# Vision tower with routed experts: embedding weights in eight pieces, attention weights on ScalarE's queue, and a threshold search that keeps one value in PSUM

**Profile.** The page is one execution under the profiler, slowest core; times in us unless marked ns, Lnnn a source line. Parts: engine busy times, 40 slices in busy tenths (PEclk is TensorE's granted clock), DMA queues, the critical chain, the costliest instruction groups (busy, mean ns, idle before and its releaser), DMA issues. The chain is left out here.

```text
span 1957.5 us, 64821 instructions
## 1 busy us (share of the span) xinstructions
PE 1651.1 (84%) x19502; PEld 1277.4 (65%) x19503; DVE 1490.8 (76%) x4064; ACT 1274.8 (65%) x2404; POOL 1369.7 (70%) x2435
## 2 busy tenths in 40 slices
PE   3469999999999999999999999997311499999998
PEld 3346767676767676766676666665211398999997
DVE  4568888888888888888888888887259666666664
ACT  0137777777777777777777777775223377777775
POOL 4246777778777878777777777773467377777775
PEclk9679999999999999999999999998555699999999
DMA  6022232323232222222222222210134111111110
GB/s 144 19 46 62 53 75 52 72 52 72 55 69 56 68 57 67 57 67 58 66 59 65 60 64 61 63 47 14 56 100 143 34 59 55 55 54 50 54 55 22
DMA packets 129935, 119.33 MB, mean 61 GB/s; under 512 B 11311, under 2 KB 123734, under 8 KB 129754
## 3 DMA queue, kind: packets, MB, share of 16 engines
q1 hardware_dynamic: 117490, 97.36, 21.2%
q0 software_dynamic: 12384, 21.21, 3.0%
HBM read 87.40 MB, written 35.59 MB: 63 GB/s over the span
## 5 line engine op out<-in xcount | busy, mean ns | idle before, releaser
L970 DVE TENSOR_REDUCE mx<-ps 128x4 f32<-128x788 f32 x384 | 374.5, 975 | 32.6 <-PE ps L755 19.2
L499 ACT ACTIVATE pt<-ps 128x788 f32<-128x788 f32 x384 | 318.2, 829 | 86.8 <-PE ps L675 86.6
L647 PE MATMUL ps<-wfs,xs 121*128 121x193 f16 x3072 | 308.5, 251 | 9.9 <-DVE xs L926 7.9
L647 PEld LDWEIGHTS ps<-wfs,xs 121*128 121x128 f16 x3072 | 254.3, 99 | 41.8 <-issue 40.7
L1513 DVE TENSOR_TENSOR hl<-hf,hh 128x512 f16<-128x512 f32 x171 | 119.2, 697 | 147.0 <-ACT hh L1310 146.2
L1388 PE MATMUL ps<-xt,w1s 128*128 128x256 f16 x1710 | 197.4, 274 | 2.3 <-issue 2.1
L623 PE MATMUL ps<-wst,t 128*128 128x384 f16 (+1 forms) x1280 | 193.8, 290 | 3.4 <-DVE rb L977 3.4
L1281 POOL DMA_INDIRECT out_dram<-orow,xr x114 | 150.0, 1316 | 64.9 <-issue 51.6
L690 PE MATMUL ps<-pt,va 128*32 128x197 f32 (+1 forms) x3072 | 170.2, 339 | 19.5 <-ACT pt L499 19.4
L675 PE MATMUL ps<-q2t,kms 64*128 64x197 f16 x1536 | 133.4, 250 | 56.4 <-ACT pt L499 54.0
L1404 PE MATMUL ps<-w2s,hh 128*128 x1368 | 180.4, 246 | 0.0
(11 more groups left out here) (247 smaller groups left out, 4156.4 us busy)
## 6 DMA issues: line engine op xcount, KB each, us to landing
xb<-in_xt_dram SPq DMA_DIRECT2D x64, 741.1 KB
xr<-records SPq DMA_DIRECT2D x57, 196.0 KB, 2.5
hp<-hx SPq DMA_DIRECT2D x64, 96.0 KB
hr<-hp SPq DMA_DIRECT2D x64, 96.0 KB
f<-in_L_ffn_w_dram SPq DMA_DIRECT2D x8, 576.0 KB
wr<-in_wr_dram SPq DMA_DIRECT2D x1, 3630.0 KB
hp<-hx SPq DMA_DIRECT2D x64, 51.0 KB
hr<-hp SPq DMA_DIRECT2D x64, 51.0 KB
```

The source lines that it names most:

```text
L499: act.activation(pt[:, :, 2 * u:2 * u + 2, :].rearrange("p k c n -> p c k n"), ps[:, 2:4, 0:2 * TOK].rearrange("p c (k n) -> p c k n", k=2 ...
L647: last = pe.matmul(ps[:, 6, t * 256:t * 256 + D + 1], xs[:, a, k, t * P:(t + 1) * P], wfs[:, w, k, :], start=(k == 0 and j == 0), stop=(k ...
L970: dve.tensor_reduce(mx[:, :, 2 * u:2 * u + 2].rearrange("p q i -> p i q"), ps[:, 0:2, 0:2 * TOK].rearrange("p i (q n) -> p i q n", q=2), A ...
```

**Old kernel.**

| | us |
|---|---|
| median of 3 runs | 1959.42 (1957.08 to 1959.76) |
| the profiled execution | 1959.41 |
| its span, first to last instruction | 1957.5 |
| busy: PE, DVE, ACT, POOL | 1651.1, 1490.8, 1274.8, 1369.7 |
| first embedding matmul | 76.10 |
| last routing instruction to first tile instruction on TensorE | 1401.59 to 1543.75 |
| mean granted clock of TensorE | 0.932 of full |

**Computes.**

```python
t = layernorm(patches(concat([x] + four shifts of x)))        # (64, 196, 3840)
h = einsum('bnp,pd->bnd', t * gamma + beta, W) + b            # d = 192
h = concat([cls_tok, h], axis=1)                              # 197 tokens
h = h + attention(layernorm(h))                               # rotary, 12 heads of 16
xf = layernorm(h).reshape(-1, 192)                            # 12608 tokens
probs = softmax(xf @ switch_w + switch_b)
routes, prob_max = argmax(probs), max(probs)
keep = rank within the expert, by falling prob_max, < capacity    # 1970
y = where(keep, expert[routes](xf), xf)                       # gelu(x w1 + b1) w2 + b2
out = h + y * prob_max
```

**Modification.** The load of `wr` becomes two loads of the rows 96 to 120 (only the first shift for the 24 rows that have no other) and eight pieces of 96 rows, one for each group, with the first image's pixels behind the fourth. The constants come in three parts, the cosine and sine tables last. The 17 transfers of the attention weights are issued by ScalarE, and these weights are centred and split before the fold, their high parts by ScalarE. The fold becomes a product by ScalarE for the first shift and four chained `scalar_tensor_tensor` on VectorE for the others; the bias and column matmuls go piece by piece; centring and splitting are done in two halves. GpSimd no longer waits for `wst`. `prow` is made and `pflat` written ahead of the barrier, `eb` read right behind it. SP writes the tails, with direct transfers at offsets that it loads into a register, and loads the experts two to seven behind them. The rows that give each tile's record and expert are made ahead of the search. The search has 29 rounds without a loop instruction, `took` lies in PSUM, and `below` is a `tensor_scalar` with a pointer. SP enters the tile loop after the count of ties (`cut_cnt`) instead of after the tables. Semaphores are regrouped to suit.

```diff
+FULL, EVEN = 97, 96
...
-STEPS = 30
+STEPS = 29
...
-            sp.dma_start(wr[:, :, :, :], wraw).then_inc(S["w_in"], 16)
             sp.dma_start(gb[:, 0, :, :], graw).then_inc(S["g_in"], 16)
-            sp.dma_start(gb[:, 1, :, :], braw).then_inc(S["b_in"], 16)
-            sp.dma_start(cst[:, :], consts).then_inc(S["c_in"], 16)
+            sp.dma_start(gb[:, 1, :, :], braw).then_inc(S["g_in"], 16)
+            sp.dma_start(cst[:, C_MULT:N_CONST], consts[:, C_MULT:N_CONST]).then_inc(S["c_in"], 16)
+            sp.dma_start(cst[:, 0:C_COS], consts[:, 0:C_COS]).then_inc(S["c_in"], 16)
+            sp.dma_start(wr[EVEN:KP, :, 0, :], wraw[EVEN:KP, :, 0, :]).then_inc(S["w_rest"], 16)
+            sp.dma_start(wr[EVEN:FULL, :, 1:SHIFTS, :], wraw[EVEN:FULL, :, 1:SHIFTS, :]).then_inc(S["w_rest"], 16)
+            def embedding(k):
+                sp.dma_start(wr[0:EVEN, k, :, :], wraw[0:EVEN, k, :, :]).then_inc(S[f"w_in{k}"], 16)
+            for k in range(KT // 2):
+                embedding(k)
+            sp.dma_start(xb[:, 0, :, 0:PATCHES], xt[0:1, :, :, :].rearrange("g p k t -> (g p) k t")).then_inc(S["x_in0"], 16)
+            for k in range(KT // 2, KT):
+                embedding(k)
...
-            sp.wait_ge(S["wz"], 1)
-            for at, c, n, w, b in ((0, 0, 2 * D, wqkv, bqkv), (W_V, 2 * D, D, wqkv, bqkv), (W_SW, 0, EXPERTS, wsw, None)):
...
+            sp.dma_start(cst[:, C_COS:C_MULT], consts[:, C_COS:C_MULT]).then_inc(S["cs_in"], 16)
...
+            act.wait_ge(S["prep"], PREP["wz"])
+            for at, c, n, w, b in ((0, 0, 2 * D, wqkv, bqkv), (W_V, 2 * D, D, wqkv, bqkv), (W_SW, 0, EXPERTS, wsw, None)):
+                act.dma_start(wstage[:, 0, at:at + n], w[0:P, c:c + n]).then_inc(S["ws_in"], 16)
...
+            def first_shift(k):
+                act.wait_ge(S[f"w_in{k}"], 16)
+                act.activation(wf[:, k, 0:D], wr[:, k, 0, :], ACT.Copy, scale=gb[:, 0, k, 0:1]).then_inc(S["first"], 1)
+            def embedding_high():
+                for k in range(2):
+                    at = slice(KT // 2 * k, KT // 2 * (k + 1))
+                    act.wait_ge(S["prep"], PREP[f"centre{k}"])
+                    act.activation(wfs[:, 0, at, :], wf[:, at, :], ACT.Copy, scale=SCALE).then_inc(S["wfs_hi"], 1)
+            def weights_high():
+                act.wait_ge(S["prep"], PREP["wcent"])
+                act.wait_ge(S["ws_in"], 16 * 13)
+                act.activation(wst[:, 0, :], wstage[:, 0, :], ACT.Copy).then_inc(S["wst_hi"], 1)
...
+                if starts(s):
+                    weights_high()
+                    for k in range(KT // 2):
+                        first_shift(k)
+                    act.wait_ge(S["zero"], 3)
+                    act.wait_ge(S["x_in0"], 16)
+                    act.activation(xs[:, 0, :, 0:PATCHES], xb[:, 0, :, 0:PATCHES], ACT.Copy).then_inc(S["xs_hi"], 1)
+                    for k in range(KT // 2, KT):
+                        first_shift(k)
+                    act.activation(xsq[:, :, 0:PATCHES], xb[:, 0, :, 0:PATCHES], ACT.Square).then_inc(S["sq"], 1)
+                    act.wait_ge(S["mem"], 1)
+                    embedding_high()
+                    return
...
+            weights()
+            pe.wait_ge(S["g_in"], 32)
+            pe.wait_ge(S["w_rest"], 32)
+            def bias(k):
+                pe.wait_ge(S[f"w_in{k}"], 16)
+                for n in range(SHIFTS):
+                    rows = KP if n == 0 else FULL
+                    last = pe.matmul(ps[:, 4, 0:D], gb[0:rows, 1, k, n:n + 1].broadcast_to([rows, P]), wr[0:rows, k, n, :],
+                                     start=(k == 0 and n == 0), stop=(k == KT - 1 and n == SHIFTS - 1))
+                return last
+            def folded(k):
+                pe.wait_ge(S["prep"], PREP[f"fold{k}"])
+                return pe.matmul(ps[:, 7, 0:D], ones[0:KP, :], wf[:, k, 0:D], start=(k == 0), stop=(k == KT - 1))
+            for k in range(KT - 1):
+                bias(k)
+                if k > 0:
+                    folded(k - 1)
+            folded(KT - 2)
+            folded(KT - 1).then_inc(S["prep_ps"], 1)
+            bias(KT - 1).then_inc(S["prep_ps"], 1)
...
-                wait(dve, S["wf"], k - 1)
-                dve.tensor_tensor(wg[:, k % 2, :, :], wr[:, k, :, :], gb[:, 0, k, :].unsqueeze(2).broadcast_to([KP, SHIFTS, D]),
-                                  ALU.mult).then_inc(S["wg"], 1)
-                dve.wait_ge(S["wg"], k + 1)
-                dve.tensor_reduce(wf[:, k, 0:D], wg[:, k % 2, :, :].rearrange("p s d -> p d s"), AX.X, ALU.add).then_inc(S["wf"], 1)
...
+                dve.wait_ge(S[f"w_in{k}"], 16)
+                dve.wait_ge(S["first"], k + 1)
+                for n in range(1, SHIFTS):
+                    if n > 1:
+                        dve.wait_ge(S["prep"], PREP[f"fold{k}"] - SHIFTS + n)
+                    dve.scalar_tensor_tensor(out=wf[0:FULL, k, 0:D], in0=wr[0:FULL, k, n, :], scalar=gb[0:FULL, 0, k, n:n + 1], in1=wf[0:FULL, k, 0:D],
+                                             op0=ALU.mult, op1=ALU.add).then_inc(S["prep"], 1)
+            dve.wait_ge(S["xs_hi"], 1)
+            dve.tensor_tensor(xs[:, 1, 0:KT // 2, 0:PATCHES], xb[:, 0, 0:KT // 2, 0:PATCHES], xs[:, 0, 0:KT // 2, 0:PATCHES], ALU.subtract).then_inc(S["xs_lo0"], 1)
+            dve.wait_ge(S["prep_ps"], PREP_PS["gs"])
+            dve.wait_ge(S["prep"], PREP[f"fold{KT - 1}"])
+            for k in range(2):
+                at = slice(KT // 2 * k, KT // 2 * (k + 1))
+                dve.scalar_tensor_tensor(out=wf[:, at, 0:D], in0=ps[0:KP, 7, 0:D].unsqueeze(1).broadcast_to([KP, KT // 2, D]),
+                                         scalar=cst[0:KP, C_CENTRE:C_CENTRE + 1], in1=wf[:, at, 0:D], op0=ALU.mult, op1=ALU.add).then_inc(S["prep"], 1)
...
+            sp.wait_ge(S["prow"], 6)
+            sp.dma_start(pflat.rearrange("a i n -> i a n"), prow[:, :, :]).then_inc(S["pf_out"], 16)
             early_done(sp)
             sp.dma_start(c3[:, :], consts3).then_inc(S["c3_in"], 16)
+            sp.wait_ge(S["pf_out"], 16)
+            for e in range(EXPERTS):
+                sp.dma_start(eb[16 * e:16 * e + 16, :, :], pflat.rearrange("a i n -> a (i n)").rearrange("a (c n) -> c a n", c=16)).then_inc(S["eb_in"], 16)
...
-            sp.wait_ge(S["plan"], PLAN["prow"])
-            sp.dma_start(pflat.rearrange("a i n -> i a n"), prow[:, :, :]).then_inc(S["pf_out"], 16)
-            sp.wait_ge(S["pf_out"], 16)
...
-            for e in range(2, EXPERTS):
-                weights(e)
...
+            sp.wait_ge(S["plan"], PLAN["tails"])
+            for e in range(EXPERTS):
+                end = sp.value_load(tails[0:1, e:e + 1], min_val=0, max_val=DUMMY - PT)
+                for t in range(2):
+                    sp.dma_start(records[bass.ds(end + t * P, P), :], padrec[:, :]).then_inc(S["tail_out"], 16)
+            for e in range(2, EXPERTS):
+                weights(e)
             sp.wait_ge(S["tail_out"], 32 * EXPERTS)
             sp.wait_ge(S["pad_out"], 32)
-            sp.wait_ge(S["plan"], PLAN["tables"])
+            sp.wait_ge(S["plan"], PLAN["cut_cnt"])
...
-            pool.wait_ge(S["plan"], PLAN["tails"])
-            pool.wait_ge(S["padrec"], 1)
-            for e in range(EXPERTS):
-                for t in range(2):
-                    pool.indirect_dma_start(records, bass.IndirectOffsetOnAxis(ap=tails[:, t, e:e + 1], axis=0), padrec[:, :],
-                                            None, bounds_check=DUMMY - 1, oob_is_err=False).then_inc(S["tail_out"], 16)
-            pool.wait_ge(S["tail_out"], 32 * EXPERTS)
...
-            pe.drain().then_inc(S["early"], 1)
-            early_done(pe)
             pe.wait_ge(S["pall"], 2 * IMAGES)
+            pe.wait_ge(S["route"], 12 * IMAGES)
             for a in range(2):
                 for t in range(2):
                     pe.transpose(ps[0:IMAGES, a, t * P:(t + 1) * P], pall[:, a, t, :], ident).then_inc(S["pt_ps"], 1)
+            pe.drain().then_inc(S["early"], 1)
+            early_done(pe)
             pe.wait_ge(S["c3_in"], 16)
...
+            took = ps[:, 6, 0:1]
...
-            with dve.Fori(0, STEPS // 5) as i:
-                for n in (5 * i + j for j in range(5)):
-                    dve.wait_ge(S["cand"], n + 1)
-                    count(pe_e[:, :], C["cand"], ALU.is_ge, "cnt", "count")
...
-                    dve.tensor_tensor(C["below"], C["lo"], C["stepc"], ALU.add).then_inc(S["halved"], 1)
...
-                    dve.scalar_tensor_tensor(out=C["took"], in0=ps[:, 2, 0:1], scalar=float(CAP), in1=C["cand"], op0=ALU.is_ge, op1=ALU.mult).then_inc(S["took"], 1)
...
-                    dve.scalar_tensor_tensor(out=C["cand"], in0=C["took"], scalar=C["stepc"], in1=C["below"], op0=ALU.add, op1=ALU.max).then_inc(S["cand"], 1)
-                    dve.tensor_tensor(C["lo"], C["took"], C["lo"], ALU.max).then_inc(S["lo"], 1)
+            dve.wait_ge(S["plan"], PLAN["start"])
```

(30 more changed lines are left out.)

245 lines of the change are left out of this document (110 added, 135 removed).

**Predicted.** Two thin stretches, the start (76.1 us) and the middle between image and tile loops (142.2), were taken as shortenable, the loops carried over. Gains of 29 and 45 make 74: 1885 us, range 1869 to 1901.

**Outcome.** Change in run time: -3.4%.

The changed kernel takes 1892.78 us (median of four runs, 1892.38 to 1893.61), the kernel before 1959.37 beside it: ratio 0.9663, 95% interval 0.9646 to 0.968. That is 66.6 less, where 74 were forecast. The span of the profiled execution is 1890.5 (1957.5 before).

A forecast was written before the change was run, and what follows sets the result against it.

The forecast's parts named there:

- Attention weights: At the start, ScalarE's 13 gating transfers land at 14 us, between bounds of 11 and 30.
- Column sums: At the start, four pairs of sums of the attention weights on TensorE take 3.5 us, to 17.5.
- Fold: VectorE's folding of embedding weights from 24.1: eight pieces at 1.76, 14.1 us, plus 5 for GpSimd, ending at 43.
- The charge: 5 us of GpSimd's 6.7 of first-image pixel work added to the fold, as both use SBUF.
- rival 1: Start gains half: weights land at 22, TensorE stays at lower clock, or both; gain 15 to 23, 1891 to 1899; chance 0.21.
- Probabilities: Between the loops, VectorE starts on the regrouped probabilities at 1415, since `pflat` is written ahead of the barrier.
- To the search: From the regrouped probabilities to the threshold search: 4.69 us plus 1.1 for moved table instructions, search from 1420.8.
- Search: Threshold search between the loops: 29 rounds of 2.27 us, 65.8, no longer held by GpSimd, ending at 1486.6.
- To the tiles: First tile instruction 97 us after the last routing; search path (1497.8) and GpSimd's low parts (1497.5) meet, taken as 1499.
- rival 4: Expert weights wait behind tail writes in SP's queue; above some 1.9 us a group this sets the first tile; chance 0.03.
- A sign of being wrong: Among the signs against the forecast: TensorE waiting over 5 us for GpSimd's last low part.
- Sum: Start gain 29 and middle gain 45 make 74 us, from 1959 to 1885.

The follow-up runs named there:

- the run with the weights first: The changed kernel with the first image's load ahead of the eight pieces and six attention transfers heading SP's queue, seven small ones on ScalarE's: 1890.4 us.
- the last run: The run with both parts, plus 16 matmuls of ones right ahead of the column sums and 8 behind the attention weights' last product: 1919.52 us.
- the run with the search undone: The changed kernel with `took` back in SBUF and `below` back as `tensor_tensor`, still 29 rounds without a loop: 1912.05 us.
- the run with 40 matmuls: The changed kernel with 40 matmuls of ones into an unused PSUM bank ahead of the column sums: 1893.32 us.
- the run with both parts: The changed kernel with tail writes behind all expert loads, finer waits for low parts, `sel` in PSUM, six attention transfers first on SP: 1880.22 us.

**Why the prediction was right or wrong.**

- **Attention weights: 14 forecast, 16.6 measured.** Within the bounds, and the largest piece of the start's delay, 2.6. Their place among the pieces' transfers decided most of it, as the run with the weights first shows.
- **Column sums: 3.5 forecast, 5.1 measured.** A mis-sized term, by 1.6. The price came from the earlier trace rows, where the sums ran behind sixteen folded matmuls and the clock came back after the first pair. In the changed kernel nothing runs on TensorE before them. With work right ahead of them they took 2.7.
- **Fold: 14.1 and 5 of GpSimd's forecast, 13.6 and 3.7 measured.** The charge was right in kind and 1.3 too high. The fold began 4.6 late (28.7 for 24.1), and gave 1.8 back. First embedding at 49.8 for 47, gain 26 to 27 for 29. TensorE's bias and folded matmuls stayed hidden, as said, if only by 0.1 ahead of the centring. What came of rival 1 is the lower clock level in the sums and part of the weights' delay; the bias of the first two pieces ran at that level too (5.50 for 20 matmul records, 3.42 in the last run), but hidden.
- **Probabilities: 13.4 forecast, 14.2 measured. To the search: 5.8 forecast, 6.7 measured;** a `tensor_scalar` of 8 columns, `dn`, took 1.28 beside GpSimd.
- **Search: 65.8 forecast, 63.1 measured.** The mechanism was right, and undoing it brings the 27 back. The round was 0.1 shorter than 2.27, the lower end that the prediction had named for PSUM and straight-line code together; the run with the search undone shows that it is the straight-line code.
- **To the tiles: 97 forecast, 100.7 measured.** The step that failed is the one that let two paths meet at 1499 and hid the tail writes: "till 1432, when the first low part ends anyway". Their end was some 3 later than the first expert's low part, and eight low parts took 77.2, from 1397.17 to 1474.35, for the 72.5 that 9.06 an expert make. That mean came from a stretch in which the third expert's weights had landed during the tail writes; now GpSimd waited 8.5 for them. This is rival 4's mechanism, at 1.6 a group, below the 1.9 from which it was to decide: it decided earlier, and cost 4. The other path was mis-sized too: 7.7 from the search's end to the first read for 6.5, and 9.1 from there to the tile for 4.7, as `vals`, `xn` and `st` were held by the same low parts. A sign of being wrong came with it, TensorE's wait of 5.66.
- **Sum.** 27.3 and 41.4, less 1.7 given back in the first tiles, stand for 29 and 44.8: 67 for 74, inside the range. At the start the weights' 2.6 and the clock's 1.6 in the sums make most of the shortfall; in the middle the low parts' 4.7 do (77.2 for 72.5). The fold's 1.8 less than forecast made up for part of it, which is luck: a charge too high stood against sums too low. The search's 2.7 less gained nothing, as the low parts ended 100.1 after the last routing, behind the tile's 97.

The Trainium skill's rule for `tensor_scalar` (SBUF — State Buffer, section Who interferes with whom), which the prediction weighed against the trace, did not touch the one column of `below`, 213 to 215 ns in every round; for the 8 columns of `dn` and the 57 of `vals` it held. `vals` started at 1464.84 and ended at 1466.94, GpSimd's subtraction of 1152 columns that had started at 1464.53 ended at 1466.90.

**What to carry to other kernels.**

An off-path engine that is freed moves up: once the search no longer waited for GpSimd, GpSimd's own chain of load, cast and subtraction set the end, and each thing queued ahead of its loads had a price. Moving a block of transfers within one queue only chooses who waits; it is free where nothing on the path stands behind it. A duration taken from a stretch with a busy TensorE doesn't hold for one that begins with it idle.

**What the runs showed of the hardware.**

- **The granted clock reads 1.00 from the program's start, even where the durations are the lower level's.** In the run with 40 matmuls, the windows above show 11 records in 2 us and then 21, both under 1.00; and the sums of the changed kernel took 1.34 under a recorded 1.00, those after the pause 1.34 under 0.50. In these traces the durations tell the level before the first recorded change.
- **Copies of VectorE end with GpSimd's memset.** In the run with both parts, from VectorE's timeline:

```profile
7.36 3.74 DVE L915 CAST idh<-cst 128x128 f16<-128x128 f32 x1 [5.72 <-DMA cst<-in_c_dram]
11.09 2.70 DVE L917 COPY code<-cst 128x2 f32<-128x2 f32 x1
```

  GpSimd's in the same stretch:

```profile
5.80 5.22 POOL L321 MEMSET qks<- 128x6144 f16 x1
10.96 2.80 POOL L321 MEMSET kms<- 128x3072 f16 x1
```

  A copy of two columns takes 2.70 and ends with GpSimd's memset, at 13.8; the centring, behind it on VectorE, is done then too, although the sums end at 11.9. The last run has the same copies to 13.8, which is why faster sums gained nothing there.
- **Twenty-four matmuls at the start cost 46 in the tile loop.** In the run with both parts and these matmuls the first tile is at 1462.74 and the span ends at 1922.9, 460.2 later; without them 1464.40, 1878.8 and 414.4. TensorE's waits behind the search in the slower run (what waited and what ended it; us in sum, times, longest):

```profile
PE ps L1471 <- issue: 30.2, 10, 4.5
```

  The instruction queue of its page (packets, MB, share):

```profile
q8 instruction: 79, 1.29, 0.3%
```

  Without them it is 34 packets and 0.56 MB. And the same queue between 1570 and 1840, inside the tile loop of the slower run, where the run without the matmuls has no packet:

```profile
q8 instruction: 37, 0.61, 1.0%
```

  Ten waits of up to 4.5 ahead of the first matmul of a tile, 30.2 of the 45.8, which no data explains, and 45 packets of instructions more, of 16 KB each, most of them within the loop. The Trainium skill, Runtime: NRT & Kernel Launch, section Instruction fetch mechanics, has a taken branch to a page of the program that isn't at hand wait for its fetch, in blocks of 16 KiB; the packets agree. That the loop's place in TensorE's program decides whether it fetches is argued, not shown: the 40 matmuls of the earlier run, in another program, left the queue at 34 packets.
